# Eleven value parts instead of twelve in each pair of attention heads

**Profile.** How to read it: one execution, slowest core, us unless ns; L and a number is a source line. 1 busy time by engine, 2 the same in 40 slices (tenths; PEclk the granted TensorE clock), 3 DMA queues, 4 the chain that set the end, 5 groups by cost and what they waited for, 6 DMA issues and landing times.

```text
span 2325.9 us, 51068 instructions
## 1 busy us (share of the span) xinstructions
PE 2293.3 (99%) x19364; PEld 1537.5 (66%) x19364; DVE 1951.1 (84%) x3154; ACT 1739.5 (75%) x3400; POOL 1180.5 (51%) x1444
## 2 busy tenths in 40 slices
PE   7999999999999999999999999999999989999998
PEld 6875444444444444444444449999999988888998
DVE  7889999999999999999999957777877765555565
ACT  4547999999999999999999997777777743333332
POOL 2114666854547666666676414333334344554444
PEclk9999999999999999999999999999999999999999
DMA  8995444442224333343332316777777754454443
GB/s 303 374 343 179 161 150 145 158 132 81 68 76 129 104 107 115 99 127 100 116 116 91 114 48 226 246 234 246 233 245 235 243 156 129 142 149 144 138 139 100
DMA packets 172597, 374.71 MB, mean 161 GB/s; under 512 B 41108, under 2 KB 87700, under 8 KB 159140
## 3 DMA queue, kind: packets, MB, share of 16 engines
q1 hardware_dynamic: 134384, 210.78, 27.9%
q0 software_dynamic: 36880, 159.87, 21.5%
q10 hardware_dynamic: 1088, 0.79, 0.1%
HBM read 240.00 MB, written 140.31 MB: 164 GB/s over the span
## 4 chain that ended last, share of the span: by engine, by line
PE 94%; DVE 3%; ACT 2%; issue 0%; DMA 0%; POOL 0%; DVEq 0%; SPq 0%; ACTq 0%; POOLq 0%
PE ps L616 92%; PE ps L629 3%; DVE mx L1108 1%; DVE mx L1111 1%; ACT qkH L915 0%; ACT ptb L935 0%; ACT pta L935 0%; DMA xr<-Xn 0%; DMA xt<-in_x 0%; DVE qkL L1096 0%; POOL rstd L1349 0%; DVE xn L1080 0%; DVE stats L1040 0%; DVE WB0c L1234 0%; DVE VB L1251 0%
## 5 line engine op out<-in xcount | busy, mean ns | idle before, releaser
L1108 DVE TENSOR_REDUCE mx<-ps 128x1 f32<-128x512 f32 x1304 | 823.8, 680 | 23.0 <-PE ps L616 22.7
L616 PE MATMUL ps<-OPS 54*128 54x512 f32 (+1 forms) x4096 | 716.5, 439 | 1.4 <-ACT ptb L935 0.5
L616 PEld LDWEIGHTS ps<-OPS 52*128 52x128 f32 (+1 forms) x4096 | 363.4, 184 | 432.3 <-ACT ptb L935 185.8
L935 ACT ACTIVATE ptb<-ps 128x512 f32<-128x512 f32 x1024 | 535.9, 620 | 32.4 <-PE ps L616 24.9
L935 ACT ACTIVATE pta<-ps 128x512 f32<-128x512 f32 x1024 | 532.2, 619 | 28.7 <-PE ps L616 19.0
L616 PE MATMUL ps<-OPS,WB 128*128 128x256 f32 (+2 forms) x2364 | 384.9, 315 | 2.9 <-DVE VB L1251 1.5
L1111 DVE TENSOR_REDUCE mx<-ps 128x2 f32<-128x1024 f32 x310 | 377.0, 1216 | 0.7 <-PE ps L616 0.4
L616 PEld LDWEIGHTS ps<-OPS,WB 128*128 128x128 f32 (+1 forms) x2364 | 332.9, 183 | 27.8 <-issue 3.3
L616 PE MATMUL ps<-ptb,VB 128*32 128x32 f32 (+7 forms) x4536 | 310.8, 367 | 0.0
L616 PE MATMUL ps<-pta,VB 128*32 128x256 f32 (+3 forms) x3056 | 298.3, 463 | 0.0
L616 PE MATMUL ps<-OPS,WB0c 128*128 128x256 f32 (+2 forms) x1248 | 206.4, 317 | 1.3 <-ACT accs L943 0.9
(11 more groups left out here) (178 smaller groups left out, 3124.5 us busy)
## 6 DMA issues: line engine op xcount, KB each, us to landing
OPS<-QKh SPq DMA_DIRECT2D x512, 64.0 KB
Xs<-zero POOLq DMA_DIRECT2D x71, 256.0 KB, 2.9
xr<-Xs SPq DMA_DIRECT2D x71, 256.0 KB, 5.2
Ys<-VB SPq DMA_DIRECT2D x71, 256.0 KB, 5.0
QKh<-qkH SPq DMA_DIRECT2D x16, 1024.0 KB, 7.3
QKl<-qkL SPq DMA_DIRECT2D x16, 1024.0 KB, 8.8
OPS<-QKl SPq DMA_DIRECT2D x256, 64.0 KB
OTd<-accs SPq DMA_DIRECT2D x64, 256.0 KB, 2.2
```

The costliest lines, as they stand in the source:

```text
L616: return self.e.matmul(o, l, r, start=start, stop=stop)
L935: self.e.activation(pt(m)[:, half * GT:(half + 1) * GT], ps[:, score_bank(n), :], ACT.Exp).then_inc(sem["exp"], 1)
L1108: self.e.reduce_max(mx[:, r % 2, hh, i, half:half + 1], ps[:, bank, :], AX.X).then_inc(sem["mxred"], 1)
```

**Timings so far.**

- median of 3 runs: 2328.53 us (2327.73 to 2332.97)
- the profiled execution: 2327.73 us, span 2325.9 us
- PE busy: 2293.3 us (99%)
- PE weight loads busy: 1537.5 us (66%)
- DVE busy: 1951.1 us (84%)
- ACT busy: 1739.5 us (75%)
- POOL busy: 1180.5 us (51%)
- granted TensorE clock: 0.998

**Computes.**

```python
Q, K, V = (xn @ W + b).reshape(B, S, H, Hd)      # for each of the three
scores = jnp.einsum('bqhd,bkhd->bhqk', Q, K) * scale + alibi
attn = jax.nn.softmax(scores, axis=-1)
out = jnp.einsum('bhqk,bkhd->bqhd', attn, V).reshape(B, S, D) @ Wo + bo
...
w = top-2 softmax of the router
y = jnp.einsum('eth,ehc,te->tc', silu(x W1) * (x W2), W3, w) + shared expert
return x + out + y
```

**Patch.** In every pair from 1 to 61 the values go in 11 parts instead of 12, of other widths (sum 4096 both times), and the score/maximum couples ("Su") between them come in other groups: 3,3,2 four times before; now 3,3,2,3,3,3,3,3,3,3,3, running across the borders of the strings. Before, 3 parts cross a 512 boundary, now 4. The units whose maxima are taken two at a time, and the two copied by ScalarE, are others; their numbers stay 5 and 2.

```diff
 PAIR = (
     "SuSuSuPSuSuSuPSuSuP",
-    "SuSuSuPSuSuSuPSuSuPT",
-    "SuSuSuPSuSuSuPSuSuP",
-    "SuSuSuPSuSuSuPSuSuP",
+    "SuSuSuPSuSuSuPSuSuT",
+    "SuPSuSuSuPSuSuSuPSu",
+    "SuSuPSuSuSuPSuSuSuP",
 )
...
-WIDTHS = 448, 224, 352, 512, 352, 192, 512, 256, 224, 512, 256, 256
+WIDTHS = 512, 224, 288, 480, 544, 256, 416, 288, 288, 480, 320
...
-DOUBLE = (2, 6, 8, 10, 14)
-COPIED = (2, 10)
+DOUBLE = (1, 5, 9, 12, 14)
+COPIED = (4, 8)
```

**Estimate beforehand.** TensorE's order decides, with VectorE's 18.30 us a pair the next limit: of 0.34 us possible saving 0.14 is lost, giving 18.44 us a pair; 0.20 x 61 = 12 us less makes 2316 us, range 2308 to 2329.

**Effect.** The edit cost 0.66% of the run time.

The changed kernel took 2344.61 us (2343.47 to 2346.1) against 2329.19 us: 1.0066 of the time of before, 95% interval 1.0053 to 1.0079, so it is slower by 0.66%, 15.4 us. A pair of heads, from one head copy (accs) to the next, takes 18.90 us where it took 18.62, and 61 pairs at up to 0.28 us make up to 17 us. (In the first nine or ten pairs, and in four later ones, before had 19.1 and after has 19.25 to 19.3.) From the first head copy to the last the profiled executions took 1175.4 us before and 1191.2 after, so the difference lies in attention.

The account below looks back on a forecast made before the run.

Parts of the forecast that it names:

- What a turn costs: Pairs 1 to 61, TensorE: one turn less between scores and values saves 0.23 + 0.14 = 0.37 us a pair.
- the further crossing: Value parts on TensorE: one more part crosses a 512 boundary, costing some 0.01 us a pair.
- What sets the end below TensorE: In each pair TensorE alone would reach about 18.28 us; VectorE's unchanged 18.30 us of busy time sets the end.
- The size of the friction: TensorE and VectorE wait for each other, exp delays some scores: 0.14 of 0.34 us a pair lost, leaving 18.44.
- The prediction's way to the slower side: Moved doubles and copies raise TensorE's waits by over 0.37 us a pair; 0.15 net gives 2338 us; slower: chance 0.12.

**Why the change made the kernel slower, and where the prediction went wrong.**

The prediction had 2316 us, between 2308 and 2329, and gave "slower" a chance of 0.12. It came to 2344.61 us. The main cause: a turn from scores to values and back was indeed saved, 0.37 us of TensorE a pair of heads, but the fewer and longer groups of score matmuls now wait 0.91 us a pair where they waited 0.27, for banks that exp on ScalarE and, close behind, the maxima on VectorE still hold. The balance is +0.27 us in most of the 61 pairs, 15.4 us in all.

- **What a turn costs, right.** The prediction read 0.23 us for a group beside its couples and 0.14 us for a value part beside its columns, 0.37 us a turn less 0.01 for the further crossing. From the trace before to the one after, value parts went from 8.56 to 8.42 us and the unheld length of the groups from 9.80 to 9.57, 0.37 us together where 0.36 were forecast. (The 0.01 for the crossing had no row behind it.) With exp and maxima both cut to 448 of 512 columns the changed kernel runs 18.22 us a pair, which is below the 18.36 us that the order of before needs unheld (8.56 + 9.80), so the saving is real once TensorE is hardly held. The Trainium skill's page "TensorEngine Tiling (Array Packing)", Tiling Modes, says that changing the tiling mode drains TensorE. The trace is in line with it: scores lie in two row halves, values in four column groups, and each turn costs those 0.37 us; no run here separates a drain from other fixed costs.

- **What sets the end below TensorE, wrong.** The prediction took VectorE's 18.30 us of busy time a pair for the next limit. Cutting the maxima on VectorE by an eighth (17.18 us busy instead of 18.57) left the steady pair at 18.89 us; cutting exp by an eighth brought 18.50. So exp holds first. ScalarE was busy 17.89 of 18.91 us, and that mean hid it: a score matmul needs the bank of the exp three scores earlier. In the pair shown after the change, three exps that begin 0.53 us behind their group end at 1011.96 us, and the third score of the next group, ready at about 1011.86, is held to 1012.01. In the order of before a short part (0.52 to 0.57 us) behind a group of three was each time followed by a group of two, which needs two banks only, and it took its unheld 0.67 to 0.68 us. In the new order four parts of 0.57 to 0.68 us stand between two groups of three, and three of the four groups behind them are held (0.97, 1.05 and 1.02 us instead of 0.89). Three more, with parts of 0.85 to 1.05 us ahead of them, take 0.97, 1.05 and 1.12 us in the stretch of the head copy and the bank copies on ScalarE. This is read from the two traces; when the parts of 0.63 and 0.68 us ahead of the last two of the four were made wider, those groups came down to 0.90 us. The Trainium skill's page "TensorEngine Tiling (Array Packing)", PSUM Bottleneck, says that tiling speeds up TensorE but not the emptying of PSUM, which may then become the bottleneck; the run with the shorter exp bears that out.

- **The size of the friction, wrong, and this is the step that decided.** The prediction put 0.14 us a pair down as lost of a possible 0.34, and forecast 18.44 us; the waits inside groups grew by 0.64, more than the whole saving of 0.37, and the pair takes 18.90. The three engines hold each other in turn: with exp relieved the pair stops at 18.50 us, where VectorE is busy for 18.37 of them, and with both relieved it takes 18.22. The longest held group of the pair, 1.12 us, keeps its length when exp or the maxima alone are cut and falls to 0.96 when both are. The run with even widths shows the same inside a pair: two waits of 0.16 and 0.13 us behind short parts went away, and 0.29 us came up at the group between them, now behind VectorE, where the part ahead had become narrower; the pair stayed at 18.91 us.

- **The new units, misread in part.** The prediction's way to the slower side blamed the double reductions and the bank copies at other units: TensorE's waits would grow by more than 0.37 us a pair, 0.15 us net and 2338 us. They did grow by more, 0.64 us, and 0.7 of the 0.91 us of waits lie in the stretch with the copies, so that this way had part of it right; what the copies' own share is stays open. The new places of the doubles are not to blame. With the new order and the old units the kernel took 2403.99 us, 59 us more than with the new units. The units are what made the new order bearable. A double reduction whose two banks lie on either side of a value part lets VectorE stand, 0.87 us each time in that kernel, and then holds half of the ring; a second double there, within one group, adds 0.56 us. The old order with the new units has three such doubles and took 2416.51 us, with VectorE idle up to 1.16 us ahead of one. In the changed kernel one double lies so too (units 2 and 3, across the 480 part), but there VectorE has the 0.41 us reduction of the copies to do, and it waited for doubles only 1.3 us in 600. That the doubles are the cause of the 59 us is read from the traces; no run moved one of them alone.

What stays open: how much of the 0.64 us comes from the head copy and the two bank copies, now within nine scores, and how much from the short parts. In the stretch behind the head copy ScalarE has no gap for 12.5 us, and the longest held groups (1.12 and 1.05 us) lie in it; no run moved the copies with everything else kept. The kernel before was not run with the shorter exp, so that its own 0.27 us of waits are read from its trace alone.

**What to carry to other kernels.**

Where three engines are each over 94% busy in a loop, a saving on one is worth only what the banks between them let through: count for each group what must have been emptied before its last matmul, and compare that with the time since the group before, not the sums of busy time. Do this for every engine that empties a bank: part widths chosen for ScalarE alone only moved the waits to VectorE. Take the units that an engine reads two at a time from within one group of their producer, and move them whenever the groups move; here that fit was worth 59 us, nearly four times the whole change. When a relief test of one engine moves nothing, relieve the next alone and both together before calling it free.

**What was not expected of the hardware.**

A single row maximum over 512 columns of PSUM is booked with 0.68 us, but six back to back take 3.68 us, 0.60 us from start to start, and a double one over 1024 columns is booked with 1.22 us and takes 1.13. Exp over 512 columns is booked with 0.62 us and three take 1.58 us, 0.48 us apart. So here a sum of booked times overstates a chained engine, and the share of busy time (98% for VectorE in both kernels) doesn't say how far it is from its limit: VectorE's busy time went from 18.30 to 18.57 us a pair with the same work.
